# Transposed attention scores: both halves of the split in one contraction of 128 rows, for four heads at a time

### What is the reference?

```python
x = x + _dwconv(x, pos_w, pos_b)                   # x is (16, 56, 56, 64)
x = x + _masa(_layernorm(x, ln1_g, ln1_b), ...)
y = _layernorm(x, ln2_g, ln2_b)
return x + gelu(y @ fc1_w + fc1_b) @ fc2_w + fc2_b

def _masa(x, mask_h, mask_w, ...):                 # 8 heads of 8 channels, SCALE = 8 ** -0.5
    q = x @ q_w + q_b
    k = (x @ k_w + k_b) * SCALE
    v = x @ v_w + v_b
    lepe = _dwconv(v, lepe_w, lepe_b)
    attn_w = softmax(einsum('bhqnd,bhknd->bhnqk', qh, kh) + mask_w)    # along each row of the image
    vw = einsum('bhnqk,bhknd->bhnqd', attn_w, vh)
    attn_h = softmax(einsum('bqwnd,bkwnd->bwnqk', qh, kh) + mask_h)    # along each column
    out = einsum('bwnqk,bknwd->bqwnd', attn_h, vw)
    return (out + lepe) @ out_w + out_b
```

### What was edited?

The channels of q and k are ordered otherwise when the weights are prepared: first by group `e` of four heads, then by channel, then by head in the group. The contraction over 128 rows before held 64 rows of q high and 64 of q low, all heads, against the key's high part doubled, and then, in a second pass of 448 columns, against its low part doubled. Now it holds for one group of four heads 32 rows each of q high, q low, q high and q low, against k high, high, low and low; a product has the 224 columns of four heads, and there are two of them, one a group. The matmuls for a pair of lines stay six in number. The filling of `qx` takes two copies a head in place of one (16 in place of 8 for two chunks, half of them on each queue), the copies to `q_hilo` are four of 32 rows in place of two of 64, and those to the key buffer eight of 32 rows in place of four of 64.

```diff
             def view(t):
-                return t[0:n, at:at + C].rearrange("p (d s) -> p d s", d=KD)
-            a = src[0:n, 0:C].rearrange("p (s d) -> p d s", d=KD)
+                return t[0:n, at:at + C].rearrange("p (e d g) -> p e d g", e=2, d=KD)
+            a = src[0:n, 0:C].rearrange("p (e g d) -> p e d g", e=2, d=KD)
...
-        k_hi2 = [sb(f"k_hi2{w}", [128, UW], BF16) for w in range(2)]
-        k_lo2 = [sb(f"k_lo2{w}", [128, UW], BF16) for w in range(2)]
+        k4 = [sb(f"k4{w}", [128, 2, UW], BF16) for w in range(2)]
...
-        def head_rows(t, width, s, n, col):
+        def strided_rows(t, width, start, n, col):
             return bass.AP(tensor=t[(slice(None),) * len(t.shape)].tensor,
-                           offset=s * width + col, ap=[[NH * width, n], [1, UW]])
+                           offset=start * width + col, ap=[[4 * width, n], [1, UW]])
...
         def fill_q(eng, i, w, heads, s_in):
-            wait(eng, hq_in[w], unit_count(i, 32))
+            wait(eng, hq_in[w], unit_count(i, 64))
             wait(eng, st_done, cnt(i, 2 * w + 1, 7, 7 - 28))
             for s in heads:
-                eng.dma_start(head_rows(qx[w], QX_ROW[w], s, 2 * KD, s * UW),
-                              head_rows(q_hilo[w], UW, s, 2 * KD, 0)).then_inc(s_in[w], 16)
+                for y in range(2):
+                    eng.dma_start(strided_rows(qx[w], QX_ROW[w], 64 * y + s % 4, 2 * KD, s * UW),
+                                  strided_rows(q_hilo[w], UW, 64 * (s // 4) + s % 4, 2 * KD, 0)).then_inc(s_in[w], 16)
...
-                sp.dma_start(q_hilo[w][0:C, :], qk_hi[w][0:C, :]).then_inc(hq_in[w], 16)
-                sp.dma_start(q_hilo[w][C:2 * C, :], qk_lo[w][0:C, :]).then_inc(hq_in[w], 16)
-            def keys_twice(i, w):
+                for e in range(2):
+                    for y, t in enumerate((qk_hi[w], qk_lo[w])):
+                        at = 64 * e + 32 * y
+                        sp.dma_start(q_hilo[w][at:at + 32, :], t[32 * e:32 * e + 32, :]).then_inc(hq_in[w], 16)
+            def keys_by_four(i, w):
                 wait(sp, qk_low, cnt(i, 2 * w + 1, 2, 2))
                 wait(sp, st_done, cnt(i, 2 * w + 1, 7, 7 - 28))
-                for y in range(2):
-                    sp.dma_start(k_hi2[w][C * y:C * y + C, :], qk_hi[w][C:2 * C, :]).then_inc(k2_in[w], 16)
-                    sp.dma_start(k_lo2[w][C * y:C * y + C, :], qk_lo[w][C:2 * C, :]).then_inc(k2_in[w], 16)
+                for e in range(2):
+                    for y, t in enumerate((qk_hi[w], qk_hi[w], qk_lo[w], qk_lo[w])):
+                        at = C + 32 * e
+                        sp.dma_start(k4[w][32 * y:32 * y + 32, e, :], t[at:at + 32, :]).then_inc(k4_in[w], 16)
...
-                for n, k in enumerate((k_hi2[w], k_lo2[w])):
+                for e in range(2):
+                    four = slice(4 * e, 4 * e + 4)
                     for r in range(2):
                         ln = line_of(v, r, j)
-                        ins = pe.matmul(out[64 * r:64 * r + L].rearrange("p (s q) -> p s q", q=L),
-                                        k[:, L * ln:L * ln + L], q[:, :, ln, :], start=False, stop=n == 1)
+                        ins = pe.matmul(out[64 * r:64 * r + L].rearrange("p (s q) -> p s q", q=L)[:, four, :],
+                                        k4[w][:, e, L * ln:L * ln + L], q[:, four, ln, :], start=False, stop=e == 1)
```

More of the change, by code:

```diff
@@ L619, in attention_phase @@
         hq_in = [sem(f"hq_in{w}") for w in range(2)]
-        k2_in = [sem(f"k2_in{w}") for w in range(2)]
+        k4_in = [sem(f"k4_in{w}") for w in range(2)]
         mx_first = sem("mx_first")
@@ L753, in fill_k @@
             for s in heads:
-                eng.dma_start(head_rows(kx[w], KX_ROW[w], s, KD, s * UW), head_rows(qk_hi[w], UW, C + s, KD, 0)).then_inc(s_in[w], 16)
+                row = 32 * (s // 4) + s % 4
+                eng.dma_start(strided_rows(kx[w], KX_ROW[w], row, KD, s * UW),
+                              strided_rows(qk_hi[w], UW, C + row, KD, 0)).then_inc(s_in[w], 16)
         def fill_q(eng, i, w, heads, s_in):
-            wait(eng, hq_in[w], unit_count(i, 32))
+            wait(eng, hq_in[w], unit_count(i, 64))
             wait(eng, st_done, cnt(i, 2 * w + 1, 7, 7 - 28))
             for s in heads:
-                eng.dma_start(head_rows(qx[w], QX_ROW[w], s, 2 * KD, s * UW),
-                              head_rows(q_hilo[w], UW, s, 2 * KD, 0)).then_inc(s_in[w], 16)
+                for y in range(2):
+                    eng.dma_start(strided_rows(qx[w], QX_ROW[w], 64 * y + s % 4, 2 * KD, s * UW),
+                                  strided_rows(q_hilo[w], UW, 64 * (s // 4) + s % 4, 2 * KD, 0)).then_inc(s_in[w], 16)
         def mask_k(eng, n, s):
@@ L838, in queries @@
                 wait(sp, qk_low, cnt(i, 2 * w + 1, 2, 2))
-                wait(sp, qx_in[w], unit_count(i, 16 * len(Q_SP), -16 * len(Q_SP)))
-                wait(sp, qx_in_sw[w], unit_count(i, 16 * len(Q_POOL), -16 * len(Q_POOL)))
-                sp.dma_start(q_hilo[w][0:C, :], qk_hi[w][0:C, :]).then_inc(hq_in[w], 16)
-                sp.dma_start(q_hilo[w][C:2 * C, :], qk_lo[w][0:C, :]).then_inc(hq_in[w], 16)
-            def keys_twice(i, w):
+                wait(sp, qx_in[w], unit_count(i, 32 * len(Q_SP), -32 * len(Q_SP)))
+                wait(sp, qx_in_sw[w], unit_count(i, 32 * len(Q_POOL), -32 * len(Q_POOL)))
+                for e in range(2):
[3 more added lines that the diff above has]
+            def keys_by_four(i, w):
                 wait(sp, qk_low, cnt(i, 2 * w + 1, 2, 2))
                 wait(sp, st_done, cnt(i, 2 * w + 1, 7, 7 - 28))
-                for y in range(2):
-                    sp.dma_start(k_hi2[w][C * y:C * y + C, :], qk_hi[w][C:2 * C, :]).then_inc(k2_in[w], 16)
-                    sp.dma_start(k_lo2[w][C * y:C * y + C, :], qk_lo[w][C:2 * C, :]).then_inc(k2_in[w], 16)
+                for e in range(2):
+                    for y, t in enumerate((qk_hi[w], qk_hi[w], qk_lo[w], qk_lo[w])):
+                        at = C + 32 * e
+                        sp.dma_start(k4[w][32 * y:32 * y + 32, e, :], t[at:at + 32, :]).then_inc(k4_in[w], 16)
             def first():
@@ L856, in first @@
                 fill_q(sp, i, 0, Q_SP, qx_in)
-                keys_twice(i, 0)
+                keys_by_four(i, 0)
                 store_v(i, 0)
@@ L871, in body @@
                         fill_q(sp, n2[0], 1 - w, Q_SP, qx_in)
-                        keys_twice(n2[0], 1 - w)
+                        keys_by_four(n2[0], 1 - w)
                 if is_there(*n3) and n3[0].rows:
@@ L1003, in scores_t @@
                     if u == 0:
-                        wait(pe, qx_in[w], unit_count(i, 16 * len(Q_SP)))
-                        wait(pe, qx_in_sw[w], unit_count(i, 16 * len(Q_POOL)))
-                        wait(pe, k2_in[w], unit_count(i, 64))
+                        wait(pe, qx_in[w], unit_count(i, 32 * len(Q_SP)))
+                        wait(pe, qx_in_sw[w], unit_count(i, 32 * len(Q_POOL)))
+                        wait(pe, k4_in[w], unit_count(i, 128))
                     if is_first(i, v):
@@ L1110, in high @@
                     wait(act, qu_in[w], unit_count(i, 16, -16))
-                    wait(act, hq_in[w], unit_count(i, 32, -32))
-                    wait(act, k2_in[w], unit_count(i, 64, -64))
+                    wait(act, hq_in[w], unit_count(i, 64, -64))
+                    wait(act, k4_in[w], unit_count(i, 128, -128))
                 wait(act, qk_proj, cnt(i, v, 2, th + 1))
@@ L1215, in low @@
                 if th == 0 and v % 2 == 0:
-                    wait(dve, hq_in[w], unit_count(i, 32, -32))
-                    wait(dve, k2_in[w], unit_count(i, 64, -64))
+                    wait(dve, hq_in[w], unit_count(i, 64, -64))
+                    wait(dve, k4_in[w], unit_count(i, 128, -128))
                 wait(dve, qk_high, cnt(i, v, 2, th + 1))
```

### What did one profiled run look like?

One profiled execution on the slowest core, in us unless ns is written; L12 is line 12 of the kernel. 1 busy time (PEld: TensorE's weight loads), 2 busy tenths in 40 slices (PEclk: granted clock), 3 DMA queues, 4 the chain that ended last, 5 costly groups with the idle time before them and its releaser, 6 DMA issues. The chain is left out here.

```text
span 376.6 us, 13022 instructions; the slowest of 8 cores (373.5 to 376.6 us)
## 1 busy us (share of the span) xinstructions
PE 286.9 (76%) x5318; PEld 188.9 (50%) x5318; DVE 251.8 (67%) x470; ACT 246.0 (65%) x466; POOL 168.0 (45%) x229
## 2 busy tenths in 40 slices
PE   2966601557589899888889999999669785777994
PEld 2766601421346555354544555555457775445663
DVE  4949978686546667776886566561269596688721
ACT  5992845488367678875667667666469725367871
POOL 8589888373032321313203141311064991259960
PEclk9998655555689999999999999999955696669999
DMA  3962076305677667756645675631149618001112
GB/s 80 182 137 45 5 158 146 91 21 140 139 154 154 140 128 135 154 108 152 130 106 121 126 161 122 144 58 25 23 100 183 125 30 147 4 0 26 45 44 66
DMA packets 82579, 38.16 MB, mean 101 GB/s; under 512 B 74072, under 2 KB 76440, under 8 KB 82520
## 3 DMA queue, kind: packets, MB, share of 16 engines
q1 hardware_dynamic: 79348, 35.02, 44.9%
q0 software_dynamic: 2496, 2.20, 2.3%
q10 hardware_dynamic: 676, 0.11, 0.2%
HBM read 9.08 MB, written 8.03 MB: 45 GB/s over the span
## 5 line engine op out<-in xcount | busy, mean ns | idle before, releaser
L1238 DVE TENSOR_REDUCE att_mm<-att_s_ps 128x8 bf16<-128x448 f32 x112 | 68.8, 622 | 39.5 <-PE att_s_ps L989 36.1
L1132 ACT ACTIVATE att_prob<-att_st_ps 128x448 f32<-128x448 f32 x84 | 45.1, 542 | 24.9 <-PE att_st_ps L1023 23.8
L782 POOL DMA_DIRECT2D band_lo<-att_mneg x16 | 8.3, 524 | 77.6 <-ACT att_mneg L1120 70.1
L1038 PEld LDWEIGHTS att_pvt_ps<-att_prob,set_vx 128*18 128x18 f32 x1344 | 18.7, 98 | 26.7 <-ACT set_mask_f L1132 10.1
L1038 PE MATMUL att_pvt_ps<-att_prob,set_vx 128*18 128x56 f32 x1344 | 27.7, 216 | 4.9 <-ACT set_mask_f L1132 2.7
L1114 ACT ACTIVATE att_qk_hi<-att_pj,set_bias 128x392 bf16<-128x392 f32 x28 | 16.4, 586 | 20.8 <-PE att_pj L940 20.5
L1219 DVE SCALAR_TENSOR_TENSOR att_qk_lo<-att_pj,set_bias,att_qk_hi 128x392 bf16<-128x392 f32 x28 | 17.4, 622 | 15.7 <-ACT att_qk_hi L1114 15.6
L1146 ACT ACTIVATE set_vx<-att_vf 56x224 f32<-56x224 f32 x64 | 25.8, 404 | 1.2
L940 PE MATMUL att_pj<-xn,set_w 128*64 128x392 bf16 x112 | 17.7, 397 | 11.2 <-DVE att_qk_lo L1219 6.4
L989 PE MATMUL att_s_ps<-band_hi,set_q_unit 120*56 120x448 bf16 x112 | 23.1, 413 | 4.1 <-DVE att_mm L1238 2.2
L989 PE MATMUL att_s_ps<-inputs 120*56 120x448 bf16 x112 | 21.2, 367 | 2.4 <-issue 2.3
(11 more groups left out here) (240 smaller groups left out, 860.9 us busy)
## 6 DMA issues: line engine op xcount, KB each, us to landing
att_k_hi<-att_qk_hi SPq DMA_DIRECT2D x16, 196.0 KB, 3.5
att_k_lo<-att_qk_lo SPq DMA_DIRECT2D x16, 196.0 KB, 4.2
pos_total<-inputs SPq DMA_DIRECT2D x4, 448.0 KB, 7.2
inputs<-in_x SPq DMA_DIRECT2D x16, 105.0 KB, 3.9
inputs<-v_scratch SPq DMA_DIRECT2D x16, 105.0 KB, 3.5
x_scratch<-pos_total SPq DMA_DIRECT2D x16, 98.0 KB
att_q_hilo<-att_qk_hi SPq DMA_DIRECT2D x8, 196.0 KB, 3.2
att_q_hilo<-att_qk_lo SPq DMA_DIRECT2D x8, 196.0 KB, 3.7
```

The costliest lines, as they stand in the source:

```text
L1038: ins = pe.matmul(pvt_ps[32 * a:32 * a + 18, n % 2, 64 * h:64 * h + L], vx[v][:, at:at + 18], prob[n % 4][:, 4 * h + a, :], start=True, st ...
L1132: act.activation(out, src, ACT.Exp).then_inc(exp_done, 1)
L1238: dve.tensor_reduce(mm[v % 2][:, NH * j:NH * j + NH], s_ps[j % 2][:, 0:S8].rearrange("p (s k) -> p s k", k=L), AX.X, ALU.max).then_inc(max ...
```

### How fast was the old version?

| what | before |
|---|---|
| median of 3 runs | 378.32 us |
| the profiled execution, its own time | 378.46 us |
| its span on the slowest core | 376.6 us |
| TensorE matmul busy, share of the span | 286.9 us, 76% |
| VectorE busy | 251.8 us, 67% |
| ScalarE busy | 246.0 us, 65% |
| GpSimd busy | 168.0 us, 45% |
| the hardware DMA queue q1 | 35.02 MB, 44.9% of 16 engines' span |
| granted TensorE clock, core 2 | 0.855 of full speed |

### What was predicted before the run?

TensorE bounds the kernel, SyncE's queue where all copies run. Five stretches give about 1 us each, the last two 2.5, the start takes back about 5: 5 us less, 373.5 us, range 364 to 381 (8 in 10).

### What happened to the run time?

Change in run time: +5.4%.

The changed kernel takes 399.13 us (median of 4 runs, 398.28 to 399.80) against 377.98 us of the kernel before beside it: a ratio of 1.054, with a 95% interval of 1.047 to 1.061. It is 21 us slower, and the forecast was 373.5 us.

A forecast was written before the change was run, and what follows sets the result against it.

The forecast's parts named there:

- The products become half as long: In the transposed scores, passes of about 0.39 us a pair of lines should take about half, saving 0.19 us.
- TensorE sets the pace: Where the change acts, TensorE is busy 20.3 of 21.5 us for two chunks; shorter products save 21 us at most.
- The forecast's sum: Five stretches give about 1 us each, the last two 2.5 each, the start takes back about 5: 5 us less.
- SyncE becomes the pace, near 21 us for two chunks: In stretches with all copies, 35 issues make 20.0 us, near 21 with gaps; TensorE's saving shrinks from 2.7 to about 1.
- The forecast's prices: On SyncE's queue, 27 issues were put at 0.61 us and 8 stores or loads at 0.44 us.
- The start loses 5 us: Ahead of the first transposed scores, ten more issues; about six (3.5 us) delay them, the rest the third chunk's fills.
- The slower side: SyncE's issues exceed 0.6 us, two chunks take 23 us, kernel near 383 us; slower by over 1% had chance 0.16.
- the added bytes: Reason given for longer SyncE issues: the queue stalls behind 14% more bytes at a DMA share of 0.68.
- The two chunks of lead: If this lead hides SyncE's lateness, the kernel takes 363 us; no separate chance given.

### Why was the prediction wrong?

The main cause of the 21 us: the change cuts its copies finer, so that SyncE's queue has 35 issues for two chunks in place of 25, and this queue, which issues in order, became the slowest part of the kernel. With these finer copies alone, the products and bytes of the kernel before kept, the kernel took 397.9 us, where the kernel before took 377.2 us and the change 399.1 us. With the whole change, but its query fills issued by GpSimd, it took 372.2 us. The step of the forecast that failed is the time of this queue, put at 20 us of issue and near 21 us with gaps for two chunks: it measured 23.6 us of issue and 25.6 us in all.

Point by point:

- **The products become half as long: right.** The forecast was 0.19 us less for each of the 112 pairs of lines. The trace shows one step of 0.20 us where two stood.
- **TensorE sets the pace, so up to 21 us are there to gain: wrong by a factor of three.** The forecast took a busy share of 94% as the pace; it is that of one of the fullest stretches, and from 127.6 to 255.5 us of the kernel before the share is 91%. With the shorter products alone (a kernel that leaves out half of the key's parts) it took 370.6 us, 6.7 us less, not 21. In the stretch from 126.4 to 249.8 us of that run TensorE was busy 13.5 us less and idle 8.9 us more. Its waits for the exponential, the maxima and the low part grew from 10.1 to 18.4 us. The growth of these waits speaks for a ring of hand-overs, TensorE to ScalarE or VectorE and back, as the pace, with TensorE's length as one part of it; no run tested it further. The forecast's sum also gives a gain to seven stretches of two chunks where the timeline has eight; the first, from 100 to 123.5 us, has none and no reason is given.
- **SyncE becomes the pace, near 21 us for two chunks: the right mechanism, and the term that was mis-sized.** It was put at 27 issues of 0.61 us and 8 of 0.44 us. The 210 issues of six rounds took 141.7 us, 23.6 us a round and not 20.0. The 27 copies of a round took 0.70 us each and not 0.61 (2.4 us a round), the eight stores and loads 0.59 us and not 0.44 (1.2 us a round): beside the plain issues some stretch, as pairs of key copies that took 1.9 to 2.8 us in place of 1.2, and eight query fills up to 6.4 us. The forecast's prices were the quiet rows of the kernel before. There 150 issues of six rounds took 96.7 us; at that mean, 0.64 us, 35 issues are an estimated 22.6 us, more than the 21.5 us of a round in the forecast even without gaps. The small gaps between issues came to 1 us a round, as forecast; near another 1 us a round, which the sum had at nothing, are two waits of a load for the store ahead of it (3.9 and 1.8 us). The round came to 25.6 us, 4 us above the 21.6 us of before, where the forecast had it below. Six such rounds are 24 us.
- **The start loses 5 us: roughly right.** The first transposed scores began at 102.8 us in place of 100.3 us, the third negated maxima in attention came 3.0 us later than before and the fifth, which have a late round in them already, 5.8 us.
- **The slower side was named: issues that stretch, with 23 us for two chunks and 383 us in all.** Slower by over 1% had a chance of 0.16, and the size was too small. What it gave as the reason, the added bytes (41.39 MB in place of 38.16 over the span, 8%; the forecast's 14% is for a stretch with all the copies), is not the cause of the loss: with the bytes of before and the finer copies alone the loss was 20.7 us, and with all the added bytes and fewer issues on SyncE there was none. The bytes may have a small part in it: the 210 issues of six rounds took 141.7 us in the change and 135.8 us with the finer copies alone, 1 us a round, read from one trace of each. The two chunks of lead did not hide the lateness, since a queue that falls behind by 4 us in every round uses up a lead.
- **Where the lateness shows is not where it arises.** In the trace TensorE stands 7.3, 5.9 and 4.8 us behind ScalarE, 18.0 us in all, and ScalarE behind a load of values. That reads like a load in the wrong place. With the store and the load put ahead of the fills the kernel took 417.2 us, slower still: the stops moved to the products that need the fills and key copies. The list held 142 us of issue in both, and its pauses for a result to store rose from 15.6 to 28.9 us.

The Trainium skill, in "DMA: Bandwidth & Descriptors", section "Anatomy of one DMA — SWDGE (gpsimd) path", says that DMA engines do not wait on semaphores and that any such wait happens on the issuing sequencer before dispatch. The run with the loads first agrees: its wait for the result held back the fills behind it, and a round grew from 25.6 to 28.6 us. The same section of the Trainium skill says that completion can be surprisingly slow where the write target is HBM. This case, where the stores go through SyncE's queue, agrees as far as it goes: the load of values that follows the store to HBM in the same list was issued 3.9 us after the store's issue ended (170.88 to 174.78 us), the wait in between is put down to that store's transfer, and in the kernel before the gap was 2.7 us (155.27 to 157.98 us).

The 0.19 us taken off a pair of lines and the 35 issues do not simply add: the products alone gave 6.7 us, the finer copies alone cost 20.7 us, and both together with the added bytes cost 21.2 us. The 6.7 us are not to be seen in the sum. That is what a queue as the pace would give, since a faster TensorE then waits longer for it; it would also come out if the products still gained something and the added bytes took it back. No run separates the two.

### What carries over to other kernels?

Count the issues of each queue for one round of the loop and multiply by the measured time of one, taken as the mean over many rounds and not from a quiet row, and add the waits in the list. A queue that comes within a few per cent of the round is a likely next bottleneck, and a lead of two chunks did not hide it here. Before a layout is changed to save matmul time, ask how many copies the new layout needs and which queue has room for them: here one line that moved eight issues to GpSimd turned 5% slower into 1% faster. When a trace shows an engine standing behind one late transfer, look at the whole list ahead of it before moving that transfer, and read what a shorter product is worth from the hand-overs, not from TensorE's busy share.

### What did the runs show of the hardware?

The time of an issue on SyncE does not fall with the size of the copy: a key copy of 64 rows took 0.59 us in the kernel before, and one of 32 rows 0.62 us in the changed one (1.23 us for two), while the landing of the high parts took 3.5 us and 2.2 us (medians of the two pages). With half the size at the same issue time, the same data need twice the queue's time. GpSimd issued the same query fills in 0.48 us each (16 in 7.63 us), less than SyncE's 0.63 us in the changed kernel (eight in 5.07 us).
